# First loads in pieces on two queues, high parts on ScalarE, GpSimd's large memsets behind the splits, two banks for the first V units

## What was changed

`x` half 0 is loaded as two pieces, one for each chunk, with a semaphore each, by SyncE; w part 0 is loaded by ScalarE's queue instead. ScalarE makes the high parts of everything but chunk 0 of half 0, and VectorE makes that one and all low parts, each behind the high part's semaphore. TensorE waits for the low part of each chunk just ahead of that chunk's three products, in all four units. GpSimd's memset of `w1[0]` and all that follows it stand behind the last split of pair 0. V units 1, 3, 5 and 7 of pair 0 use the bank `ps_o`, and V unit t of pair 0 waits for the copy of V unit t - 2.

```diff
         @block.sync
-            sp.dma_start(xT_raw[:, :, 0:half], xT_d[:, :, 0:half]).then_inc(s["x_in0"], 16)
-            sp.dma_start(w_raw[:, 0, :], w_attn_d[0, :, 0, :]).then_inc(s["wqk_in0"], 16)
+            for c in range(DC):
+                sp.dma_start(xT_raw[:, c, 0:half], xT_d[:, c, 0:half]).then_inc(s[f"x_in0{c}"], 16)
...
         @block.gpsimd
+            pool.wait_ge(s["wqk_split"], 2)
+            pool.wait_ge(s["wv_split"], 1)
             g.memset(w1[0][:, :, :], 0.0).then_inc(s["x0_written"], 1)
...
-            pool.wait_ge(s["wqk_split"], 2)
-            pool.wait_ge(s["wv_split"], 1)
             pairs_loop(pool, split_parts)
...
+        def v_bank(p, t):
+            return ps_o if isinstance(p, int) and p == 0 and t % 2 == 1 else ps_v
...
             def qk_unit(p, hh, u, fill=False):
                 for c in range(DC):
+                    if fill:
+                        pe.wait_ge(s["x_split"], u // 2 * DC + c + 1)
...
-                if not (fill and t == 0):
+                if isinstance(p, int) and p == 0:
+                    if t >= 2:
+                        pe.wait_ge(s["v_evac"], t - 1)
+                else:
                     pe.wait_ge(s["v_evac"], TT * p + t)
...
-            pe.wait_ge(s["x_split"], 2)
-            for u in range(2):
+            for u in range(4):
                 qk_unit(0, 0, u, fill=True)
-            pe.wait_ge(s["x_split"], 4)
-            for u in range(2, 4):
-                qk_unit(0, 0, u)
...
         @block.scalar
+            act.dma_start(w_raw[:, 0, :], w_attn_d[0, :, 0, :]).then_inc(s["wqk_in0"], 16)
+            def high_x(half, c):
+                act.wait_ge(s["x_in1" if half else "x_in01"], 16)
+                cols = slice(half * 512, (half + 1) * 512)
+                A(xT_hi[:, c, cols], xT_raw[:, c, cols], ACT.Copy).then_inc(s["x_hi_act"], 1)
+            def high_w(part, hi, loaded):
+                act.wait_ge(s[loaded], 16)
+                A(hi[:, :], w_raw[:, part, :], ACT.Copy).then_inc(s["w_hi_act"], 1)
+            high_w(0, wqk_hi[0], "wqk_in0")
+            high_x(0, 1)
+            high_x(1, 0)
+            high_x(1, 1)
+            high_w(2, wv_hi, "wv_in")
+            high_w(1, wqk_hi[1], "wqk_in1")
...
         @block.vector
+            dve.wait_ge(s["x_in00"], 16)
+            chained(v.tensor_copy(xT_hi[:, 0, 0:512], xT_raw[:, 0, 0:512]))
+            low_x(0, 0)
+            dve.wait_ge(s["w_hi_act"], 1)
+            low_w(0, wqk_hi[0], wqk_lo[0], s["wqk_split"])
+            for n, (half, c) in enumerate(((0, 1), (1, 0), (1, 1))):
+                dve.wait_ge(s["x_hi_act"], n + 1)
+                low_x(half, c)
+            dve.wait_ge(s["w_hi_act"], 2)
+            low_w(2, wv_hi, wv_lo, s["wv_split"])
+            dve.wait_ge(s["w_hi_act"], 3)
+            low_w(1, wqk_hi[1], wqk_lo[1], s["wqk_split"])
```

More of the change, by code:

```diff
@@ L204, in build_decoder_layer @@
         ps_h = (bank[0], bank[1], bank[6], bank[7])
-        names = """x_in0 x_in1 acc_in wqk_in0 wqk_in1 wv_in wo_in misc_in
-            x0_written slots_zeroed
+        names = """x_in00 x_in01 x_in1 acc_in wqk_in0 wqk_in1 wv_in wo_in misc_in
+            x0_written slots_zeroed x_hi_act w_hi_act
             zeroed ident_ready mask_ready x_split wqk_hi_ready wqk_split wv_hi_ready wv_split wo_hi_ready wo_split
@@ L625, in qk_unit, with v_unit @@
                 last.then_inc(s["qk_done"], 1)
-            def v_unit(p, t, fill=False):
+            def v_unit(p, t):
                 if t == 0:
                     pe.wait_ge(s["wv_split"], p + 1)
-                if not (fill and t == 0):
+                if isinstance(p, int) and p == 0:
+                    if t >= 2:
+                        pe.wait_ge(s["v_evac"], t - 1)
+                else:
                     pe.wait_ge(s["v_evac"], TT * p + t)
                 for c in range(DC):
-                    last = three(ps_v[:, 0:D], xT_hi[:, c, t * P:(t + 1) * P], xT_lo[:, c, t * P:(t + 1) * P],
+                    last = three(v_bank(p, t)[:, 0:D], xT_hi[:, c, t * P:(t + 1) * P], xT_lo[:, c, t * P:(t + 1) * P],
                                  wv_hi[:, c * 256:(c + 1) * 256], wv_lo[:, c * 256:(c + 1) * 256],
@@ L738, in attend @@
                         pv(prev_p, prev, fill=first_pair and st == 1)
-            pe.wait_ge(s["x_split"], 2)
-            for u in range(2):
+            for u in range(4):
                 qk_unit(0, 0, u, fill=True)
-            pe.wait_ge(s["x_split"], 4)
-            for u in range(2, 4):
-                qk_unit(0, 0, u)
             for t in range(4):
-                v_unit(0, t, fill=True)
+                v_unit(0, t)
             pe.wait_ge(s["ident_ready"], 7)
@@ L1056, in v_evac @@
                 act.wait_ge(s["v_done"], TT * p + t + 1)
-                A(V[:, t, :], ps_v[:, 0:D], ACT.Copy).then_inc(s["v_evac"], 1)
+                A(V[:, t, :], v_bank(p, t)[:, 0:D], ACT.Copy).then_inc(s["v_evac"], 1)
             def z_high(p, st):
@@ L1340, in inverse, with low_x, low_w @@
                 return v.reciprocal(dst, dst)
-            def split_x(half):
+            def low_x(half, c):
                 cols = slice(half * 512, (half + 1) * 512)
[L1345 to L1352, removed]
+                v.tensor_tensor(xT_lo[:, c, cols], xT_raw[:, c, cols], xT_hi[:, c, cols].bitcast(f32),
+                                ALU.subtract).then_inc(s["x_split"], 1)
+            def low_w(part, hi, lo, done):
                 v.tensor_tensor(lo[:, :], w_raw[:, part, :], hi[:, :].bitcast(f32), ALU.subtract).then_inc(done, 1)
```

## The computation

```
k = einsum('ihd,bpd->biph', W_K, x)      # 16 heads, head size 128
q = einsum('ihd,bpd->biph', W_Q, x)
v = einsum('ihd,bpd->biph', W_V, x)
scores = causal(q k^T);  attn = softmax(scores / sqrt(d));  z = attn v
x = layernorm(x + W_O z)                 # then cross-attention, then experts
```

## Where the time went without the edit

| | us |
|---|---|
| median of 3 runs | 605.74 |
| lowest and highest | 604.71, 606.5 |
| the profiled execution's own time | 604.01 |
| its span in the trace | 602.3 |
| TensorE busy | 544.7 (90%) |
| VectorE, ScalarE, GpSimd busy | 364.1, 312.8, 169.2 |

### Profiler output for the unedited kernel

One profiled execution on the slowest core, in us unless ns is written; L12 is line 12 of the kernel. 1 busy time (PEld: TensorE's weight loads), 2 busy tenths in 40 slices (PEclk: granted clock), 3 DMA queues, 4 the chain that ended last, 5 costly groups with the idle time before them and its releaser, 6 DMA issues.

```text
span 602.3 us, 12690 instructions
## 1 busy us (share of the span) xinstructions
PE 544.7 (90%) x3906; PEld 473.5 (79%) x3906; DVE 364.1 (60%) x1142; ACT 312.8 (52%) x856; POOL 169.2 (28%) x280
## 2 busy tenths in 40 slices
PE   2899999999999999999989899998879999999930
PEld 2689989898998989899878566655469999999930
DVE  6075565646556565655576766776586556656545
ACT  1355454545545455454546777755643645545523
POOL 5131212213121231300544689140720100000353
PEclk9999999999999999999999999989989999999985
DMA  8740040502204050182000000020211534444224
GB/s 272 262 185 27 22 172 17 192 17 110 92 24 174 17 192 0 53 344 108 2 2 1 1 2 4 3 72 2 105 53 50 206 148 175 183 177 174 59 80 124
DMA packets 18405, 58.77 MB, mean 98 GB/s; under 512 B 3169, under 2 KB 7521, under 8 KB 13761
## 3 DMA queue, kind: packets, MB, share of 16 engines
q1 hardware_dynamic: 14048, 38.00, 17.4%
q10 hardware_dynamic: 1728, 12.58, 5.4%
q0 software_dynamic: 2592, 7.74, 3.8%
HBM read 35.83 MB, written 22.41 MB: 97 GB/s over the span
## 4 chain that ended last, share of the span: by engine, by line
PE 78%; DVE 9%; issue 4%; POOL 3%; ACT 2%; DMA 2%; DVEq 1%; POOLq 0%; ACTq 0%; SPq 0%
PE bank L608 13%; PE bank L610 13%; PE bank L609 13%; PE bank L941 6%; PE bank L665 5%; PE bank L647 4%; PE bank L655 4%; PE bank L827 3%; PE bank L666 2%; PE bank L646 2%; PE bank L765 2%; PE bank L843 2%; DVE w_lo L1611 2%; PE bank L693 1%; PE bank L787 1%
## 5 line engine op out<-in xcount | busy, mean ns | idle before, releaser
L1298 ACT ACTIVATE hT<-bank,b 128x128 f32<-128x128 f32 x152 | 53.4, 367 | 66.4 <-PE bank L941 63.2
L941 PE MATMUL bank<-xgT,w 128*128 128x128 f32 x608 | 71.7, 276 | 0.5 <-issue 0.5
L941 PEld LDWEIGHTS bank<-xgT,w 128*128 128x128 f32 x608 | 70.0, 193 | 1.0 <-issue 1.0
L608 PE MATMUL bank<-xT_hi,wqk_hi 128*128 128x512 f32 x128 | 56.4, 441 | 11.0 <-DVE wqk_lo L1353 11.0
L1069 ACT ACTIVATE Pr<-Sm,nmax 128x128 f32<-128x128 f32 x64 | 25.8, 403 | 71.1 <-DVE nmax L1362 71.0
L1362 DVE CUSTOM_DVE_ANT_0 Sm<-bank,mask 128x128 f32<-128x128 f32 (+1 forms) x128 | 40.9, 356 | 34.2 <-PE bank L647 34.0
L1497 DVE TENSOR_REDUCE xnmax<-bank 128x2 f32<-128x512 f32 x64 | 43.8, 689 | 24.5 <-PE bank L806 23.6
L610 PE MATMUL bank<-xT_hi,wqk_lo 128*128 128x512 f32 x128 | 51.2, 400 | 0.0
L609 PE MATMUL bank<-xT_lo,wqk_hi 128*128 128x512 f32 x128 | 50.8, 397 | 0.0
L608 PE MATMUL bank<-w_hi,hT_hi 128*128 128x256 f32 x152 | 45.2, 297 | 5.5 <-DVE hT_lo L1624 5.4
L1162 ACT ACTIVATE xPT<-bank 128x512 f32<-128x512 f32 x64 | 37.6, 596 | 19.5 <-PE bank L827 19.2
(11 more groups left out here) (244 smaller groups left out, 1510.2 us busy)
## 6 DMA issues: line engine op xcount, KB each, us to landing
w<-in_w ACTq DMA_DIRECT2D x12, 1024.0 KB, 6.3
w_raw<-in_w_attn SPq DMA_DIRECT2D x32, 256.0 KB, 3.6
x_slots<-w SPq DMA_DIRECT2D x8, 1024.0 KB, 5.5
y_slots<-w SPq DMA_DIRECT2D x7, 1024.0 KB, 7.4
w<-in_w SPq DMA_DIRECT2D x4, 1024.0 KB, 7.8
y_slots<-ys POOLq DMA_DIRECT2D x19, 128.0 KB, 2.1
xg<-x_slots SPq DMA_DIRECT2D x18, 128.0 KB, 2.1
xT_raw<-in_xT SPq DMA_DIRECT2D x2, 512.0 KB, 5.6
```

The source lines that it names most:

```text
L608: mm(out, lh, rh, start=start, stop=False)
L941: last = mm(ps_h[f % 4][:, 0:P], w1[e % 2][:, c, f * P:(f + 1) * P], xgT[:, c, :], start=c == 0, stop=c == DC - 1)
L1298: A(hT[:, f, :], ps_h[f % 4][:, 0:P], ACT.Gelu_apprx_tanh, bias=b1[:, e, f:f + 1])\
```

## Timing with the edit

Run time went down by 1.2%.

| | before | changed |
|---|---|---|
| median of 4 runs each, us | 605.23 | 598.06 |
| lowest and highest | 603.24, 606.5 | 594.18, 598.91 |
| the profiled execution's own time | 604.01 | 598.91 |
| its span | 602.3 | 596.9 |

The ratio of the times is 0.9883, with a 95% interval of 0.9846 to 0.9919: faster by about 7 us, and by 4.9 to 9.3 us if one goes by the interval. I had predicted 598.7 (596.0 to 601.8).

The account below looks back on a forecast made before the run. TensorE's own work bounds 30 to 300 us, so an earlier start shifts it all. Gains 3.6 - 0.2 + 2.8 + 0.8 = 7.0 us off 605.74 give 598.7, range 596 to 601.8.

Parts of the forecast that it names:

- First product: TensorE's first product at the start: 7.4 us instead of 11.03, from earlier loads and a shorter chain, gain 3.6.
- The second chunk: x chunk 1, needed three products after the first at 8.7 us: a stall of 0.2, 0.8 at worst.
- The clock: TensorE after its first product: the same 4 us at the low level as before, no gain or loss.
- V units: Gaps between V units 0 to 4 of pair 0: two banks nearly close them, gain 2.8 us, bounds 2.2 and 2.94.
- V unit 6: Wait ahead of V unit 6: with `ps_o` it needs only V unit 4's copy, gain 0.8 us.
- The slow cast: VectorE's first cast takes 0.42 us with late memsets; rival: 2.65 again, 2.2 of the gain lost, 600.9, chance 0.06.
- Own queue worth nothing, 600.4: Rival at the loads: w part 0 on ScalarE's queue still lands at 7.6 us, gain 5.3 in all; chance 0.12.
- Behind the table load: Rival on ScalarE: w is issued behind the table load, 1.3 us later, time 600.0; chance 0.09.
- Slower by a clock that stays low: Rival on TensorE: start stalls keep the clock at 1.2 GHz into the steps, costing 12 us, time 611; chance 0.03.
- What is hidden stayed hidden: Work moved on other engines, such as GpSimd's memsets at about 12 to 18 us, delays nothing: cost 0.
- the first scores: First scores on TensorE, a sign of being right: at about 18.6 us, 25.0 before.
- the likeliest case: The forecast itself, chance 0.62: whole kernel at 598.7 us, spanning 596.9 to 600.

Follow-up runs that it names:

- e12_gated: Changed kernel, but SyncE waits for x chunk 1 to land before issuing any further load; first transposes at 24.05 us, 598.56 us in a single execution.
- e2_memsets: Kernel before, with only GpSimd's large memsets moved behind the splits; median 602.74 us, ratio 0.9961 to the kernel before.
- e5_one_queue: Changed kernel with w part 0 loaded on SyncE's queue, between the two pieces of x half 0; median 599.33 us, ratio 0.9916 to the kernel before.
- e3_loads: Changed kernel with GpSimd's large memsets early again, as in the kernel before; median 598.59 us, ratio 0.9901 to the kernel before.
- e4_chunk_first: Changed kernel with chunk 0's products of Q/K units 0 and 1 both ahead of chunk 1's; median 596.91 us, ratio 0.9867 to the kernel before.
- e13_warm_short: Changed kernel, all parts on VectorE, chunk 0's products of Q/K units 0 and 1 first, 9 identity products ahead; median 596.71 us, ratio 0.9859.
- e8_dve_splits: Changed kernel with all high parts on VectorE again, as before the change; median 595.75 us, ratio 0.9883 to the kernel before.

## Afterwards

### Why the prediction was right

The sum was 7.0 us, and the lead at the first transposes was 6.78; the medians are 7.2 apart. The mechanism was the one forecast. But the first product fell just outside the span of 6.5 to 9.2 that I had given for being right, and one of the signs of being wrong came true, a wait of over 0.8 among the first six products. They belong to two terms that were mis-sized, with opposite signs; the list takes them first and then the rest:

- *First product*: 7.4 forecast (gain 3.6), 6.42 measured (gain 4.6). I had let both loads land at 5.35, when their bytes had landed together before; they landed at 4.6 and 4.9, near the lower bound of 4.5. The step that VectorE would be the last to be ready was right in kind.
- *The second chunk*: stall 0.2 forecast, with 0.8 as the worst; 1.2 measured in the profiled execution (1.00 of it idle in the trace), and 0.2 in the second execution of the same kernel. I had put the landing at 7.6, where it was; what I missed is that the first product came earlier and so the need did too (7.9, not 8.7). e12_gated shows that the late landing is due to the loads issued behind it. I had allowed that the dip of the rate might go; it stayed (94 to 127 GB/s in each half microsecond from 4.5 to 6 us, where it was 74 to 143 before), and it stayed in e2_memsets too (86 to 135), so the memsets don't make it.
- *The clock*: I charged the same 4 us at the low level. It was 5.8 from the first product, 1.2 of them stall. Over all kernels without warm products it lay between 3.1 and 5.8 us, and at 6.5 in e5_one_queue (in e12_gated the wait of 1.56 us leaves it open between 4.9 and 7.0); where in that range it falls no run explains. The cost of 0.4 here was inside the bound of 0.5, but it has either sign.
- *V units*: 2.8 forecast, 2.88; V unit 6: 0.80 forecast, 0.81. These came out within 0.1 in each kernel that has the two banks.
- *The slow cast*: the step that it goes with the memsets is shown by e2_memsets and e3_loads. The rival that it would stay is out.
- *Own queue worth nothing, 600.4*: right in its rule and wrong in its price. The second queue is worth 0.5 us, but w part 0 lands at 5.4 even on SyncE's queue, since only 256 KB stand before it, not at 7.6.
- *Behind the table load*: out; the issue is at 0.87 and the table load at 1.32.
- *Slower by a clock that stays low*: not in the start. A clock that stays low for long does exist in this kernel, 27 us at a stretch in the profiled executions of e4_chunk_first and e13_warm_short, but behind 390 us and in some executions only.
- *What is hidden stayed hidden*: GpSimd's memsets end before 17, its first split of the next pair runs from 17.6, and TensorE has no wait from 9.07 to 300.
- *Slips of the text*: the first scores, 25.0 less 6.2, should have been forecast at 18.8 and not 18.6 (they came at 19.22); and the chances of a faster kernel add up to 0.95 and not 0.94.

The two errors of 1 us did not cancel by luck. The fourth product was forecast at 8.9 (8.7 and a stall of 0.2) and came at 9.07: it waits for x chunk 1, whose landing I had right, so whatever the first product gains beyond that is given back there. The sum took the two terms as independent, and so the lower end of the likeliest case, 596.9, counts a gain of 4.5 at the first product without the longer stall that must follow it. What was luck is that landing: it came at 7.6 in one execution of the changed kernel and at 6.7 in the other, and the lead at the transposes was 6.78 and 8.58. The times can't tell the two apart, since their interval reaches from 4.9 to 9.3 us.

### What to carry to other kernels

Before the first product, follow each operand from its landing and ask which engine's fills run beside it: moving GpSimd's large memsets behind the splits was what let the earlier landings count. Loads that are not needed first should not be queued right behind the ones that are, for they delayed x chunk 1 by 1.4 and 2.3 us in the two executions of the changed kernel. But count what then lands late: e12_gated, the only kernel here that held them back, began its first transposes later than the changed kernel did. And when a change is worth 1 us, compare the stretch it touches in the traces, not the medians: the low-clock stretches elsewhere go with differences of several us from one execution of the same kernel to the next.

### What the runs showed of the hardware

- The granted clock reads 1.00 through the first products, though they stand 0.43 us apart and then 0.23. The pace of the products, not that column, shows the level at the start.
- The rise to the higher of TensorE's two levels came 3.1 us after the first product in one execution and 5.8 in another of the same kernel. Products of no use raise it as well: 18 instructions on the identity from 2.55 to 6.2 were enough for the first real product to run fast.
- TensorE was at the low level from 392 to 419 us in e4_chunk_first while it was busy for 28.96 of the 30 us from 390 to 420, so what keeps the clock low there is not idle time of TensorE. Ahead of the fall, from 388 to 392, it was busy for 2.92 of 4 us. The same dip stands in e8_dve_splits (4.91 of 6 us from 388 to 394), where the clock did not fall; in the 13 other executions it fell in that part of the program, in ten of them for 3.4 us. What decides it is open.
- A VectorE cast of 0.43 us took 2.49, 2.65 and 3.35 beside GpSimd's memsets, and ended at 8.03 in all three kernels, whichever time it had started.
- A rounding copy of 128x512 from SBUF is 0.63 us on ScalarE and 0.43 on VectorE.
